# Column taps as 32x32 tiles over pairs of packs, one routing pass per half, its second half in PSUM

**Trace summary.** One profiled execution on the slowest core, in us unless ns is written; L12 is line 12 of the kernel. 1 busy time (PEld: TensorE's weight loads), 2 busy tenths in 40 slices (PEclk: granted clock), 3 DMA queues, 4 the chain that ended last, 5 costly groups with the idle time before them and its releaser, 6 DMA issues.

```text
span 68.8 us, 1445 instructions
## 1 busy us (share of the span) xinstructions
PE 55.0 (80%) x511; PEld 44.8 (65%) x511; DVE 45.4 (66%) x148; ACT 21.9 (32%) x64; POOL 23.7 (34%) x50
## 2 busy tenths in 40 slices
PE   1996599999999999925999997680598669986950
PEld 1963298778778899906899955340596376954930
DVE  0028988999199390095705949999999939829720
ACT  5126233184065040075510136982061300203000
POOL 5860412699960000000000000689929001097000
PEclk9999999999999999998569999975557975799999
DMA  0761222100000000000000000000000000000062
GB/s 0 205 159 29 67 16 88 38 0 0 10 0 0 0 0 0 0 0 0 14 0 0 5 0 0 0 0 0 0 0 0 0 0 0 14 0 0 0 229 76
DMA packets 3457, 1.63 MB, mean 24 GB/s; under 512 B 2074, under 2 KB 3450, under 8 KB 3450
## 3 DMA queue, kind: packets, MB, share of 16 engines
q1 hardware_dynamic: 3450, 1.54, 8.5%
HBM read 1.02 MB, written 0.52 MB: 22 GB/s over the span
## 4 chain that ended last, share of the span: by engine, by line
PE 54%; DVE 31%; issue 6%; POOL 4%; ACT 2%; POOLq 0%; DVEq 0%
PE bank L939 18%; PE bank L897 15%; PE bank L920 5%; PE bank L1035 4%; DVE mix L750 3%; DVE gated L773 3%; PE bank L1043 2%; PE bank L949 2%; DVE gater L767 2%; POOL paired L363 2%; PE bank L1015 2%; PE bank L911 2%; DVE rstd L656 2%; PE bank L882 2%; DVE den L735 1%
## 5 line engine op out<-in xcount | busy, mean ns | idle before, releaser
L356 POOL TENSOR_TENSOR gated<-p_copy,gater 128x512 f32<-128x512 f32 x7 | 7.4, 1069 | 24.8 <-ACT p_copy L481 24.8
L939 PE MATMUL bank<-xn,m_bd 128*128 128x240 f32 (+3 forms) x56 | 13.0, 391 | 0.0
L939 PEld LDWEIGHTS bank<-xn,m_bd 128*128 128x128 f32 x56 | 11.5, 211 | 1.0 <-issue 0.2
L897 PE MATMUL bank<-z_tok,xn_tok 32*32 32x224 f32 (+3 forms) x256 | 10.5, 309 | 0.7 <-POOL z_tok L327 0.6
L1035 PE MATMUL bank<-ident,gated 128*128 128x128 f32 x48 | 8.4, 350 | 2.4 <-POOL gated L356 2.4
L1035 PEld LDWEIGHTS bank<-ident,gated 128*128 128x128 f32 x48 | 7.7, 186 | 3.8 <-issue 3.8
L897 PEld LDWEIGHTS bank<-z_tok,xn_tok 32*32 32x32 f32 x256 | 8.2, 105 | 2.9 <-DVE xn_tok L584 1.0
L1015 PE MATMUL bank<-we,t 32*128 32x256 f32 x64 | 8.2, 449 | 1.5 <-ACT p_copy L481 0.8
L773 DVE TENSOR_TENSOR gated<-bank,gater 128x512 f32<-128x512 f32 x9 | 5.8, 684 | 2.6 <-PE bank L1015 2.6
L1015 PEld LDWEIGHTS bank<-we,t 32*128 32x128 f32 x64 | 4.6, 193 | 3.6 <-issue 3.4
L949 PE MATMUL bank<-centre_wr,t 128*128 128x160 f32 x16 | 3.3, 332 | 2.5 <-DVE t L620 2.5
(11 more groups left out here) (89 smaller groups left out, 90.2 us busy)
## 6 DMA issues: line engine op xcount, KB each, us to landing
x_sb<-in_x_dram SPq DMA_DIRECT2D x2, 128.0 KB, 2.1
x_sb<-in_x_dram SPq DMA_DIRECT2D x1, 256.0 KB, 2.9
out_dram<-out_sb SPq DMA_DIRECT2D x1, 256.0 KB, 2.2
out_dram<-out_sb SPq DMA_DIRECT2D x2, 128.0 KB, 1.9
wr_sb<-in_L_ffn_expert_w_dram SPq DMA_DIRECT2D x4, 32.0 KB
p_sb<-in_L_conv_p_dram SPq DMA_DIRECT2D x1, 128.0 KB
w_sb<-in_L_conv_w_dram SPq DMA_DIRECT2D x1, 112.0 KB
w_sb<-in_L_conv_w_dram SPq DMA_DIRECT2D x1, 84.0 KB
```

What stands on the lines that cost most here:

```text
L356: pool.tensor_tensor(unit_slot(unit), p_copy[:, k, :, :, :], unit_gates(unit), ALU.mult).then_inc(s_srp, 1)
L897: ins = pe.matmul(ps_g[n][p * C:(p + 1) * C, k0 * C:k1 * C], xn_tok[rows, p * BLOCKS + b, :], z_tok[rows, b0:b0 + k1 - k0, :].rearrange("p ...
L939: ins = pe.matmul(ps_conv[p][:, 0:S].rearrange("p (y w) -> p y w", w=W)[:, :, o0:o1], m_bd[:, h, i, d, :, :].rearrange("p n c -> p (n c)") ...
```

**Old kernel.**

| | us |
|---|---|
| median of 3 runs | 70.39 (70.39 to 70.51) |
| the profiled execution | 70.6 |
| its span | 68.8 |
| PE busy | 55.0 (80%) |
| PE weight load busy | 44.8 (65%) |
| DVE busy | 45.4 (66%) |
| ACT busy | 21.9 (32%) |
| POOL busy | 23.7 (34%) |
| chain that ended last | PE 54%, DVE 31%, issue 6%, POOL 4%, ACT 2% |

**Reference program.**

```python
# x: (16, 32, 16, 16); n images, c channels, s = h*w
def conv(x):                       # of the channel-normalised x
    xp = pad(x, 6 rows above and below)
    t1 = stack([xp[:, :, 2*k:2*k+h, :] for k in range(7)], axis=2)
    t3 = p3 * (p2 * t1)
    t6 = dilated_depthwise_rows(roll(p4 * x, 1, axis=3), w6)   # 3 taps, dilation 3
    t7 = conv2d(x, w7)                                         # 7 taps along w, 32 -> 224 channels
    t8 = einsum('ncs,nks->nck', x, t3) / sqrt(s)
    return einsum('nck,nks->ncs', t8, t7) / sqrt(7 * c) - t6

def ffn(t):                        # of the normalised tokens
    top_p, top_i = top_k(softmax(t @ router_w + router_b), 2)  # of 8 experts
    top_p = top_p / sum(top_p)
    return sum_k(top_p[k] * (t @ expert_w[top_i[k]] + expert_b[top_i[k]]))

x = x + conv(ln_over_channels(x))
t = tokens(x); out = from_tokens(t + ffn(ln(t)))
```

**Modification.** The column taps use the 32x32 weights directly, four quads and two packs at each of the seven shifts. The second pack of each half writes its quads one place further on in the partitions (turned), and its correlations do so too; a turned identity moves its residual input in PSUM, ScalarE copies its t1, and its output is turned back by two stores. Normalisation goes in two groups of two packs; VectorE scales the tokens that GpSimd scaled. Routing takes the two packs of a half in step; in half 1 its logits, keys and statistics lie in PSUM. GpSimd weights units 2 to 9 instead of 0 to 6. The gates are turned by one transpose for each half in place of four, without the split into three parts. Packs 2 and 3 have pairs of experts added (by GpSimd and by VectorE) before TensorE sums them; before, tiles 4 and 5 (pack 2) had.

```diff
+    POOL_UNITS = [2, 3, 4, 5, 6, 7, 8, 9]
...
     SUM_ORDER = [0, 1, 2, 3, 4, 5, 6, 7]
+    PAIRED = {2: "gpsimd", 3: "vector"}
+    Y_ORDER = [0, 1, 2]
...
+        GROUPS = [(0, 2), (2, 2)]
+        X_LOADS = [(0, 1), (1, 1), (2, 2)]
...
+        def route(f, name, h, g):
+            if h == 0:
+                return {"l": lg, "k": key1}[name][:, h, g, :]
+            at = (f % SMALL_BANKS) * 2 * GB * E + (0 if name == "l" else GB * E)
+            return ps_route[:, at:at + GB * E].rearrange("p (g e) -> p g e", e=E)
+        def stat(name, h):
+            if h == 0:
+                return {"y": y2, "n": n2, "w": w1r, "r": rstd2}[name][:, h, :]
+            at = 4 * GB * E + "ynwr".index(name) * GQ
+            return ps_route[:, at:at + GQ]
 
         def product_bank(unit):
...
+        def paired_sum(engine, name, tile):
+            for n in range(QUADS):
+                wait_gated(engine, tile // SH * QUADS + n)
+            engine.tensor_tensor(gated[:, tile, 0:E // 2, :, :], gated[:, tile, 0:E // 2, :, :],
+                                 gated[:, tile, E // 2:E, :, :], ALU.add).then_inc(s_pair[name], 1)
...
+            for k, g in enumerate(Y_ORDER):
+                p0, n = Y_GROUPS[g]
+                sp.wait_ge(s_outv, Y_ORDER.index(g) + 1)
+                for p in range(p0, p0 + n):
+                    back = turn(p) * C
+                    sp.dma_start(out_v[0:128 - back, p, :], out_sb[back:128, p, :]).then_inc(d_out, 16)
+                    if back:
+                        sp.dma_start(out_v[128 - back:128, p, :], out_sb[0:back, p, :]).then_inc(d_out, 16)
+            sp.wait_ge(d_out, 16 * (PACKS + HALVES))
 
         @block.gpsimd
...
+            def second_pack(h):
+                p = h * PH + 1
+                act.wait_ge(s_conv, p + 1)
+                act.activation(t1[:, p, :], ps_conv[p][:, 0:S], ACT.Copy).then_inc(s_t1[1], 1)
 
...
+            def tokens_scaled(g):
+                b0, b1 = blocks_of(g)
+                dve.wait_ge(s_xnt, g + 1)
+                dve.tensor_tensor(z_tok[:, b0:b1, :], xn_tok[:, b0:b1, :],
+                                  p2_tok[:, :].rearrange("p (o c) -> p o c", o=1).broadcast_to([128, b1 - b0, C]),
+                                  ALU.mult).then_inc(s_zv, 1)
...
+            def first_pack(h):
+                p = h * PH
+                dve.wait_ge(s_xt6, COLS6 * (h + 1))
                 dve.wait_ge(s_conv, p + 1)
-                dve.tensor_tensor(t1[:, p, :], ps_conv[p][:, 0:S], xt6[:, p, :], ALU.add).then_inc(s_t1, 1)
+                dve.tensor_tensor(t1[:, p, :], ps_conv[p][:, 0:S], xt6[:, p, :], ALU.add).then_inc(s_t1[0], 1)
 
             def wide(ap):
...
-            def correlations(p, steps=range(BLOCKS)):
-                pe.wait_ge(s_xnt, group_of(p) + 1)
-                pe.wait_ge(s_z, p + 1)
+            def correlations(packs, steps=range(BLOCKS)):
+                pe.wait_ge(s_xnt, group_of(packs[0]) + 1)
+                pe.wait_ge(s_zv, group_of(packs[0]) + 1)
                 order = sorted(range(BLOCKS), key=lambda b: abs(2 * b - BLOCKS + 1))
                 for step in steps:
                     b = order[step]
                     k0, k1 = max(0, MID - b), min(SHIFTS, BLOCKS + MID - b)
-                    b0 = p * BLOCKS + b + k0 - MID
-                    for n in range(QUADS):
-                        rows = slice(n * C, (n + 1) * C)
-                        ins = pe.matmul(ps_g[n][p * C:(p + 1) * C, k0 * C:k1 * C],
-                                        xn_tok[rows, p * BLOCKS + b, :],
-                                        z_tok[rows, b0:b0 + k1 - k0, :].rearrange("p b c -> p (b c)"),
-                                        start=(step == 0), stop=(step == BLOCKS - 1))
-                    if step == BLOCKS - 1:
-                        ins.then_inc(s_g, 1)
+                    for p in packs:
+                        b0 = p * BLOCKS + b + k0 - MID
+                        for n in range(QUADS):
+                            rows, slot = slice(n * C, (n + 1) * C), (n + turn(p)) % QUADS
+                            ins = pe.matmul(ps_g[p][slot * C:(slot + 1) * C, k0 * C:k1 * C],
+                                            xn_tok[rows, p * BLOCKS + b, :],
+                                            z_tok[rows, b0:b0 + k1 - k0, :].rearrange("p b c -> p (b c)"),
+                                            start=(step == 0), stop=(step == BLOCKS - 1))
+                        if step == BLOCKS - 1:
+                            ins.then_inc(s_g, 1)
 
...
-            def column_taps(p):
-                h, i = p // PH, p % PH
-                pe.wait_ge(s_mta, 2 * (h + 1))
-                pe.wait_ge(s_mtv, 2 * (h + 1))
-                pe.wait_ge(s_xn, group_of(p) + 1)
-                before = [o for o in range(p) if ps_conv[o] is ps_conv[p]]
-                if before:
-                    pe.wait_ge(s_t1, before[-1] + 1)
+            def column_taps(h, steps=range(TAPS)):
+                packs = (h * PH, h * PH + 1)
+                pe.wait_ge(s_mt, h + 1)
+                pe.wait_ge(s_xn, group_of(packs[1]) + 1)
+                pe.wait_ge(s_gsb, h + 1)
                 order = sorted(range(TAPS), key=lambda d: abs(d - MID))
-                for step, d in enumerate(order):
+                for step in steps:
+                    d = order[step]
                     off = d - MID
-                    o0, o1 = max(0, -off), min(W, W - off)
-                    ins = pe.matmul(ps_conv[p][:, 0:S].rearrange("p (y w) -> p y w", w=W)[:, :, o0:o1],
-                                    m_bd[:, h, i, d, :, :].rearrange("p n c -> p (n c)"),
-                                    xn[:, p, :, o0 + off:o1 + off], start=(step == 0), stop=(step == TAPS - 1))
-                ins.then_inc(s_conv, 1)
+                    w0, w1 = max(0, -off), min(W, W - off)
+                    for p in packs:
+                        for n in range(QUADS):
+                            rows, slot = slice(n * C, (n + 1) * C), (n + turn(p)) % QUADS
+                            ins = pe.matmul(ps_conv[p][slot * C:(slot + 1) * C, 0:S]
+                                            .rearrange("p (y w) -> p y w", w=W)[:, :, w0:w1],
+                                            m_t[rows, h, p % PH, d, :], xn[rows, p, :, w0 + off:w1 + off],
+                                            start=(step == 0), stop=(step == TAPS - 1 and turn(p) == 0))
+                        if step == TAPS - 1 and turn(p) == 0:
+                            ins.then_inc(s_conv, 1)
+                if steps[-1] < TAPS - 1:
+                    return
+                pe.wait_ge(s_xt6, COLS6 * (h + 1))
+                p = packs[1]
+                pe.matmul(ps_conv[p][:, 0:S], ident2[:, (QUADS - 1) * C:(QUADS - 1) * C + 128], xt6[:, p, :],
+                          start=False, stop=True).then_inc(s_conv, 1)
 
...
             def below_largest(f):
                 h, g = stream_groups(f)
                 last_step(f)
-                stepped(f, dve.tensor_tensor(lgd[:, h, g, :], lg[:, h, g, :], wide(top1[:, h, g]), ALU.subtract))
+                stepped(f, dve.tensor_tensor(route(f, "l", h, g), route(f, "l", h, g), wide(top1[:, h, g]), ALU.subtract))
...
+            def in_step(h, *steps):
+                for step in steps:
+                    for f in (2 * h, 2 * h + 1):
+                        step(f)
+            first_pack(0)
+            square_sums2(0)
+            square_sums2(1)
+            deviations2(0)
+            in_step(0, scaled_logits)
             m_turned(1)
-            m_high(1)
-            square_sums2(0)
-            residual(1)
-            gate_steps_of(0, 0, 5)
-            square_sums2(1)
-            gate_steps_of(0, 5, 7)
-            residual(2)
-            gate_steps_of(0, 7, 15, 1, 7)
+            in_step(0, logits, largest, below_largest, first_keys, first_key)
+            in_step(0, first_choice, without_first, second_largest, second_equals, second_keys, second_key,
+                    second_choice)
+            first_pack(1)
+            in_step(0, mixed_second)
+            first_weights(0)
+            in_step(0, mixed)
+            scaled_weights(0)
+            in_step(0, scaled_gates)
+            gate_products(0)
             square_sums2(2)
-            gate_steps_of(0, 15, 16, 1, 7)
-            residual(3)
-            gate_steps_of(0, 16, 21, 1, 7)
-            gate_steps_of(1, 14, 16, 2, 14)
             square_sums2(3)
-            gate_steps_of(1, 16, 21, 2, 14)
-            gate_steps_of(2, 7, 21, 3, 7)
-            for r in range(14, 21):
-                gate_steps_of(3, r, r + 1)
-                if r % 2 == 0 and r < 20:
-                    gate_products(VECTOR_UNITS[(r - 14) // 2])
-            for unit in VECTOR_UNITS[3:]:
+            gate_products(1)
+            deviations2(1)
+            in_step(1, scaled_logits, logits, largest, below_largest, first_keys, first_key, first_choice,
```

(124 more changed lines are left out.)

559 lines of the change are left out of this document (220 added, 339 removed).

**Effect.** New time over old: 0.760, so faster.

| | before | after |
|---|---|---|
| median, us | 70.41 (70.37 to 70.64, 6 runs) | 53.52 (53.45 to 53.75, 6 runs) |
| ratio after / before | | 0.760 (0.758 to 0.762) |
| span of the profiled execution, us | 68.8 | 51.3 |
| PE, DVE busy, us | 55.0, 45.4 | 43.0, 36.1 |
| mean granted clock of TensorE | 0.901 | 0.998 |

The kernel takes 16.9 us less.

The account below looks back on a forecast made before the run. TensorE's chain of waits was taken to bound most of the first 40 us, then VectorE's routing to 55 us. Earlier routing, no tap wait, undrawn routing and added work: 70.4 - 6 - 3 - 5 + 1 = 57.4 us; predicted 57.5, range 54 to 63.

Parts of the forecast that it names:

- Overlap of the pairs: Turned second pack gives eight disjoint tiles: correlations lose 4.5 us, first taps 2.3 us, VectorE's wait for second taps 3 us.
- pairs that do not overlap: Correlations and taps on TensorE: if a pair does not overlap beyond four tiles, the time is near 64 us.
- Correlations wait for two packs: Start of the correlations: they wait for two packs and for VectorE's token scaling, +1.5 us.
- Routing freed of GpSimd: Second group's routing in PSUM: GpSimd no longer draws out about six VectorE operations, 0.88 us each, 5 us saved.
- the rest of the sum: Smaller terms: correlations' wait +1.5 us, block-diagonal weight copies gone 0.7 us, pair sums and stores +1.5, shorter sums 0.5 back.
- dropped weight copies: Before the taps: the copies into block-diagonal weights go, saving 0.7 us.
- pair sums, stores and shorter sums: Two VectorE pair sums and six stores for three add 1.5 us; shorter TensorE sums give 0.5 us back.
- Tail: Pair sums and stores, less TensorE's shorter sums: +1 us in the forecast's sum.
- A reading: Profile of the kernel before: VectorE nine tenths busy or more from slice 24 to 32, 39.6 to 55 us.
- The rival for a slower kernel: Four quads writing one PSUM bank run one after another: 87 us instead of 23, time past 120 us; slower 0.06.

**Why the prediction missed: the terms it priced came near, what it took for neutral was not.**

The forecast was 57.5 us with a range of 54 to 63; 53.5 us was measured. The direction and most of the gain were as forecast, the size was not.

**Main cause.** The largest part of the gain, 8.8 of 16.9 us, is that correlations and taps of two packs run on eight disjoint 32x32 tiles at once: with the second packs not turned, so that both use the same four tiles, the kernel took 62.3 us, and the busy time of correlations and taps nearly doubled (5.6 to 10.2 us, 6.1 to 11.4 us). The other large part is routing in PSUM, 4.9 us by the medians: back in SBUF, 58.4 us. With both undone it took 67.2 us, so they add up (13.7 us), and the rest of the change brings 3.2 us by the medians (70.4 - 67.2), or 2.4% by the ratio of runs made side by side.

**Overlap of the pairs (4.5 us off the correlations, 2.3 off the first taps, 3 off VectorE's wait for the second): right.** 9.8 us were forecast and 8.8 measured. Without the overlap routing began 7.0 us later, the wait for the second taps of 2.3 us came back, and the stretch behind routing was 0.8 us shorter. The forecast's own time for pairs that do not overlap, near 64 us, counted only the first two terms; it was 62.3 us. The Trainium skill, TensorE: Matmul & The Clock Gate, Part 3 on packing small matmuls, says that products at different tile positions run concurrently; the traces agree, with the 128 correlations in 5.6 us on eight tiles and 10.2 us on four.

**Correlations wait for two packs (+1.5 us forecast): right**, +1.1 us (8.38 to 9.49 us).

**Routing freed of GpSimd (-5 us forecast): near in size, in part by luck, and wrong as a price on the kernel before.** The forecast counted six drawn-out steps of VectorE and took them for 5 us of the end. Put back into the new order, they delayed the last scaled gates by 5.0 us, but with TensorE's clock held up they cost only 3.3 us. The rest of the 4.9 us, about 1.6 (0.6 to 1.9 by run), came by the clock, which the forecast did not count: TensorE idled for 2.8 us, its clock fell to 0.50 (1.2 GHz), and 11 filler products in the gap brought 58.4 us down to 56.8. In the kernel before, with these steps gone alone (GpSimd's products cut to an eighth), VectorE was busy 4.6 us less and the kernel only 1.4% faster: VectorE waited 2.2 us for ScalarE and 2.5 us for TensorE instead, behind work queued in order and, from 46.6 to 56 us, at a clock near 0.50. Which of the two hid the steps is not shown; with fillers alone, which held the clock up, that kernel gained nothing, as TensorE then waited 2.2 us for VectorE.

The Trainium skill, SBUF — State Buffer, section Who interferes with whom, says: "A DVE instruction with two SBUF inputs contends with a GpSimd instruction that reads SBUF", where DVE is VectorE. It says that one with at most one such input, outside the 2-port performance modes, does not. The traces agree: beside GpSimd's products, sums with both inputs in SBUF took up to 2.04 us a pair, a pair of reductions 0.33, and the same sums with one input in PSUM 0.36.

**The step that failed: the rest of the sum.** Longer waits of the correlations, dropped weight copies, pair sums, stores and shorter sums were put at +1.8 us net (+1.5 - 0.7 + 1), and the new order of the work and TensorE's clock at nothing. The runs show about -3.2 us in its place: with the packs not turned and routing in SBUF, 67.2 us for 70.4. By the profiles of these two, routing began 0.2 us earlier, its stretch was 22.9 us for 28.1, and the stretch behind it 12.4 us for 9.9: 5.2 us gained, 2.5 us lost. By the traces about 1.4 of the 5.2 us are the clock: before, it fell to 0.50 at the taps of packs 2 and 3, which held the chain for 6.8 us; the same taps at the full clock took 5.4 us, in the kernel before with fillers placed behind them. In the new order the clock did not fall there. The cause of the other 3.8 us stays open. Before, the four streams of routing were laced with waits for taps, copies and transposed gates of other streams; now half 0's routing runs through, and half 1's after it. How the 3.8 us divide between that, fewer small operations and the work that moved to ScalarE was not tried. This term is off by 5.0 us, more than the whole miss of 4 us; the turn gave 1 us less than forecast.

**Tail (+1 us forecast): too small**, +2.7 us. One part is known: without VectorE's pair sums the kernel took 52.65 us, 0.9 us less. They hold back the first output's addition, and so the first three stores, until 46.25 us.

**A reading.** The forecast has VectorE nine tenths busy from 39.6 us; slice 24 shows four tenths, and the full stretch is slices 25 to 32, 41.3 to 55.0 us. No term of the sum hung on it.

**Chances.** 0.93 for faster was borne out. The rival for a slower kernel, four quads serialised because they write one PSUM bank, did not occur: the 128 correlations into one bank for each pack took 10.2 us without the turn, as they had taken 10.5 us over four banks.

**What to carry to other kernels.**

Where small products from two independent groups share TensorE, lay one group's outputs one partition block further on, so that the pair covers disjoint tiles, and pay for it at the store. Price a drawn-out operation only after asking what waits next on the other engines' in-order queues, and whether TensorE will idle long enough for its clock to fall: about 5 us of VectorE's time were worth 1.4% in the old order and 3.3 us, with the clock's share 4.9 us, in the new one. When several stages are reordered at once, follow one stretch from its first to its last operation; summing changed operations alone misses the waits between them.

**What the runs showed of the hardware that was not expected.**

An idle stretch of TensorE cost twice. With routing half 1 back in SBUF it stood without work for 2.8 us, the clock fell to 0.50 in that gap and stayed there until about 49.5 us, almost 9 us after work came back, and 12 records of expert products took 2.53 us, against 1.58 at the full clock. In the kernel before, filling such gaps lifted the mean clock from 0.92 to 0.975 in runs of about 69 us and gained nothing.

Chains of small VectorE operations ran as fast in PSUM, with GpSimd's products beside them, as in SBUF without: in the kernel after, most pairs of 128x64 elements took 0.34 to 0.35 us in half 0 (SBUF) and 0.34 to 0.36 us in half 1 (PSUM).

Four 32x32 products that read different partitions wrote one PSUM bank side by side, each its own 32 partitions: their 256 records, 309 ns each, took 10.2 us, and 10.5 us with a bank for each of the four.

The same wait of TensorE need not have the same end. Ahead of the taps of packs 2 and 3 it stood for 2.05 us both in the profile of the kernel before and in that of the kernel before with fillers behind those taps; the clock fell to 0.50 in the first and stayed at 1.00 in the second.
